# First batch's diagonal terms: one halving on VectorE and four rows added by TensorE; queries and keys loaded ahead of values; new orders on all engines

## The chip, the cores and the metric

The program runs on the 8 cores of one Trainium2 chip. Each core computes two of the sixteen batches (batch 0 and 1 below) and none waits for another. The metric is the device time of the slowest core, in microseconds (us). TensorE is called PE, VectorE DVE, ScalarE ACT, GpSimd POOL, SyncE SP.

## The reference

```python
q, k, v = (einsum('btm,hmd->bthd', x, w) for w in (w_aq, w_ak, w_av))   # 16 heads of 128, x is 16 x 128 x 256
q, k = rope(q), rope(k)
s = einsum('bihd,bjhd->bhij', q, k) / 128 - 1e30 * (i < j)
x = layernorm(x + einsum('bihd,hdm->bim', einsum('bhij,bjhd->bihd', softmax(s), v), w_ao))
# mixing along the channels: groups of 8 channels, convolution of all products of two context channels of a group
kv = einsum('bhil,bhjl->bijhl', ctx, ctx)
out = causal_convolution(kv, ssm_kernel) + kv * D
x = layernorm(x + einsum('bijhl,bhil->bjhl', out, x))
# eight experts, two chosen per token by sigmoid of the router's logits, and a shared expert
x = layernorm(x + shared(x) + sum_e expert_e(probs_e * x))
```

All is fp32. Where `x` is 128 tokens by 256 channels of one batch, the second step has for each channel j of a group of eight the sum over the eight i of out[i, j] * x[i].

## The kernel before

Each engine has a list of calls, written out by hand, which it goes through in order; semaphores hold it where its inputs or its buffers aren't ready. The order is everything: a call that waits holds back all that stands behind it on its engine.

**Split weights.** A product in fp32 takes PE two slow passes, so most operands are split in a high part (`set_hi`, a copy that rounds to fp32r) and a low part (`set_lo`, what is left over), and three fast products take the place of one (L410 to L412, L372 to L374). `set_hi` is on ACT or DVE, `set_lo` on DVE or POOL, and the two count up `parts_set`. q0a, k0a are the halves of the first group of heads that come first; v0a, v0b are the two blocks of its values' weights.

**Attention.** Four groups of four heads. `project_qk(n)`, n from 0 to 15, makes queries (even n) or keys (odd n) of two heads and both batches in one of two PSUM banks (12 products; of n = 0 and 1 the first half is plain fp32, L408). On DVE then `cross(n)`, `scale(n)`, `rotate(n)`; project_qk(n) waits for rotate(n - 2), whose bank it takes. `project_v(hg, b)` makes values, `copy_v` on ACT empties them; project_v(0, 0) is plain fp32 (L428) and needs no parts. Of a unit (heads, batch): `scores`, `mask_max` (DVE), `exp` (ACT), `invert` (DVE), `normalise_probs` (POOL), `turn_probs`, `copy_probs` (ACT), `mix`, `set_o_hi` (ACT), `set_o_lo` (DVE), `out_proj_hi`, `out_proj_lo`. Units 0 to 4 hold all of batch 0; 5, 6 and 7 are the rest of batch 1.

**Channel mixing.** `make_kv` (POOL) makes products of the context, `add_skip` (DVE) adds D to the Toeplitz matrices, `convolve` (PE) and `copy_y` (ACT) give y. When x1 of a batch is there (`add_x`, `moments_of`, `normalise_x1`), PE turns it (`turn_x1`, L529), DVE multiplies in `make_terms` (L1058, L1061): eight rows per block of 128 channels, in z. For batch 1 PE then adds: `put_x1` puts x1 in the bank (L535), `add_rows` transposes and adds eight rows per block (L544). For batch 0 DVE adds: `add_terms` 0 to 2 halve the rows three times (L1069), step 3 adds x1's own rows (L1072), `turn_u` transposes the sum (L553). Then `moments_of("x2")` (L1031), its rstd on POOL (L1350), `normalise_x2` (L1040), `turn_x2` (L559), `set_x2T_hi` (ACT, L820), `set_x2T_lo`.

**FFN.** `shared_gate_up`, `gate_up` (L565 to L569), router's choice on DVE, `silu` on ACT, `set_h`, `turn_h` (L610), `add_down_hi` and `add_down_lo` (L625, L631). Batch 0 leads, batch 1 follows between its steps.

SP issues all loads in one order; a load into a buffer in use waits for its last reader and holds back the later ones (q2, k2: L285 ff.; v2 for project_v(0, 1)). ACT issues one (v0a).

Of the kernel before, what the change touches and what calls it, by code (L numbers as in the profile page):

```python
# [9 lines left out]
ALU = mybir.AluOpType  # L10
# [52 lines left out]
H_ORDER = [(0, 0), (0, 1), (1, 0), (0, 2), (1, 1), (1, 2), (1, 3)]  # L63
# [80 lines left out]
def program(nc, d, out):  # L144
# [23 lines left out]
    for n, cols in [("s", SHARED_COLS)] + [(str(e), PAIR) for e in range(EXPERT_PAIRS)]:  # L168
# [76 lines left out]
    sum_added, x1_set, x1_turned, u_set, u_turned, x2_set, x2_turned, x2T_hi, x2T_lo, centred, out_set, rest_set = (semaphore(n) for n in (  # L245
        "sum_added", "x1_set", "x1_turned", "u_set", "u_turned", "x2_set", "x2_turned", "x2T_hi", "x2T_lo", "centred", "out_set", "rest_set"))
# [38 lines left out]
    with block:  # L285
        @block.sync
        def _(sp):
# [55 lines left out]
            load_toe(0)  # L343
            load("q2")
            load_toe(1)
            load("k2")
            load_ctx()
            load("o0")
            load("o1")
            load("q3")  # L350
            load("o2")
            load("k3")
            load("g0")
            load("g1")
            load("g2")
            load_toe(2)
            load("d0")
            load("gs")
            load("v3")
            load("d1")  # L360
            load_toe(3)
            load("g3")
# [7 lines left out]
        def _(pe):  # L370
# [166 lines left out]
            def add_rows(k):  # L537

                pe.wait_ge(term_set[1], 2 * k + 1)
                for r in range(TERMS):  # L540
                    if r == TERMS // 2:
                        pe.wait_ge(term_set[1], 2 * k + 2)
                    row = z[1][:, k, r].rearrange("p g c -> p (g c)")
                    mm = nc.tensor.matmul(ps_n[1][:, DIM + k * P:DIM + (k + 1) * P], row, ident, is_transpose=True, start=False,  # L544
                                          stop=k == BLK - 1 and r == TERMS - 1, skip_group_check=True)
                if k == BLK - 1:
                    mm.then_inc(u_turned, 1)

            def turn_u():

                pe.wait_ge(u_set, 1)
                for k in range(BLK):
                    mm = nc.tensor.transpose(ps_n[0][:, DIM + k * P:DIM + (k + 1) * P], z[0][:, k, 0].rearrange("p g c -> p (g c)"), ident)  # L553
                mm.then_inc(u_turned, 1)
# [92 lines left out]
            project_qk(6)  # L647
            scores(1)
            project_v(2, 0)
            project_qk(7)  # L650
            turn_probs(0)
            project_v(2, 1)
            project_qk(8)
            project_qk(9)
            mix(0)
            scores(2)
            convolve(1)
            project_qk(10)
            project_qk(11)
            convolve(0)  # L660
            turn_probs(1)
            project_qk(12)
            out_proj_hi(0)
            project_qk(13)
            scores(3)
            mix(1)
            project_qk(14)
            convolve(2)
            turn_probs(2)
            project_qk(15)  # L670
            out_proj_hi(1)
            out_proj_lo(0)
            out_proj_lo(1)
            mix(2)
            scores(4)
            out_proj_hi(2)
            turn_probs(3)
            scores(5)
            project_v(3, 0)
            mix(3)  # L680
            turn_probs(4)
            scores(6)
            out_proj_lo(2)
            convolve(3)
            mix(4)
            out_proj_hi(3)
            convolve(4)
            scores(7)
            turn_probs(5)
# [17 lines left out]
            out_proj_lo(7)  # L707
            turn_x2(0)
            shared_gate_up(0)
            gate_up(0, 0)  # L710
            turn_x1(1)
            put_x1()
            gate_up(0, 1)
            add_rows(0)
            gate_up(0, 2)
            add_rows(1)
# [3 lines left out]
            turn_x2(1)  # L720
            add_down_lo(0, 0)
            turn_h(0, 1)
            shared_gate_up(1)
            gate_up(1, 0)
            add_down_hi(0, 1)
            gate_up(1, 1)
            gate_up(1, 2)
            turn_h(1, 0)
            gate_up(1, 3)
            gate_up(1, 4)  # L730
            add_down_lo(0, 1)
            turn_h(0, 2)
            put_x2()
            turn_h(1, 1)
            add_down_hi(1, 0)
            add_down_hi(0, 2)
            add_down_lo(1, 0)
            add_down_lo(0, 2)
            add_down_hi(1, 1)
            turn_h(1, 2)  # L740
            add_down_lo(1, 1)
            turn_h(1, 3)
            add_down_hi(1, 2)
# [722 lines left out]
```

## Time and profile before

| | us |
|---|---|
| three runs | 116.7, 118.2, 129.12 (median 118.2) |
| the profiled execution | 118.27 |
| its span, slowest core (core 7) | 116.5 |
| spans of the eight cores | 113.8 to 116.5 |
| busy PE, DVE, ACT, POOL | 107.2, 88.5, 63.5, 54.4 |

Spans run from the first to the last instruction of a core; what lies around them makes the rest of the execution's time. PE is busy 92% of the span, DVE 76%. Busy time of PE counts a product until its modelled end, so a row of products overlaps and small waits can hide in it.

### The profile page before, as it was taken

To read this page: it belongs to the slowest core of one execution; us is meant where nothing else is said; L and a number is where in the kernel's file an instruction comes from. 1 tells how busy PE (TensorE), PEld (TensorE's weight loads), DVE (VectorE), ACT (ScalarE), POOL (GpSimd) and SP (SyncE) were. 2 spreads that over 40 slices of the span, in tenths; PEclk is the share of its full clock that TensorE was granted. 3 is DMA by queue.
4 is the path that set the end of the run, shared out by engine and by line. 5 is a ranking of instruction groups with operands and counts; after the bars stand their busy time and mean duration, and the time that the engine had idled before them with its cause. 6 is when DMAs were issued, how large, how long until landed. Compare 5 with 4: busy or idle time off the path is not lost.

```text
span 116.5 us, 2325 instructions; the slowest of 8 cores (113.8 to 116.5 us)
## 1 busy us (share of the span) xinstructions
PE 107.2 (92%) x814; PEld 97.8 (84%) x814; DVE 88.5 (76%) x239; ACT 63.5 (54%) x165; POOL 54.4 (47%) x43
## 2 busy tenths in 40 slices
PE   6969999999949999999999999979979999999950
PEld 6929888998949999999998999969858889889940
DVE  0049999699999899789579799669784976566571
ACT  4035729082359558999748986972316233454311
POOL 1001369977199998899953033250074009100020
PEclk9999999999999999999999999999999999999997
DMA  2999974989999951799760000000000000000011
GB/s 39 218 308 308 310 253 189 250 227 284 332 318 300 302 210 7 225 388 295 311 172 11 0 0 0 8 0 0 0 0 0 0 0 0 6 0 3 0 45 45
DMA packets 7770, 15.62 MB, mean 134 GB/s; under 512 B 592, under 2 KB 4432, under 8 KB 7760
## 3 DMA queue, kind: packets, MB, share of 16 engines
q1 hardware_dynamic: 7616, 15.23, 42.4%
q10 hardware_dynamic: 144, 0.26, 0.9%
q8 instruction: 6, 0.10, 0.4%
q14 instruction: 4, 0.03, 0.1%
HBM read 15.22 MB, written 0.26 MB: 133 GB/s over the span
## 4 chain that ended last, share of the span: by engine, by line
PE 66%; DMA 15%; DVE 7%; issue 3%; POOL 3%; ACT 2%; SPq 1%; POOLq 1%; DVEq 0%
DMA wk_raw<-in_k 10%; PE bank L443 6%; DMA wv_raw<-in_v0a 5%; PE bank L472 5%; PE bank L410 4%; PE bank L493 4%; PE bank L412 4%; PE bank L411 4%; PE bank L565 4%; PE bank L515 4%; PE bank L569 4%; PE bank L566 4%; PE bank L501 3%; PE bank L625 2%; PE bank L516 2%
## 5 line engine op out<-in xcount | busy, mean ns | idle before, releaser
L1331 POOL TENSOR_TENSOR prob<-prob,rinv 128x512 f32<-128x512 f32 x8 | 9.3, 1158 | 10.8 <-DVE rinv L1008 10.8
L1326 POOL TENSOR_TENSOR wq_lo<-wq_raw,wq_hi 128x1024 fp32r<-128x1024 f32 (+1 forms) x4 | 8.5, 2134 | 12.0 <-ACT wq_hi L757 11.2
L786 ACT ACTIVATE prob<-prob,nmax 128x128 f32<-128x128 f32 x32 | 12.5, 399 | 1.9 <-DVE nmax L1002 1.9
L976 DVE TENSOR_TENSOR crossed<-bank,tables 128x512 f32<-128x512 f32 x16 | 11.0, 687 | 2.7 <-PE bank L412 2.5
L1326 POOL TENSOR_TENSOR wk_lo<-wk_raw,wk_hi 128x1024 fp32r<-128x1024 f32 (+1 forms) x4 | 8.8, 2188 | 5.5 <-ACT wk_hi L757 5.5
L981 DVE TENSOR_TENSOR bank<-bank,tables 128x512 f32<-128x512 f32 x16 | 11.1, 695 | 0.3
L990 DVE TENSOR_TENSOR rot<-bank,crossed 128x512 f32<-128x512 f32 x16 | 10.9, 684 | 0.3
L410 PE MATMUL bank<-xT_hi,wk_hi 128*128 128x256 f32 x30 | 8.9, 297 | 1.5 <-POOL wk_lo L1326 1.5
L1350 POOL TENSOR_TENSOR rstd_x<-var_x,half_neg 128x1 f32<-128x1 f32 x4 | 2.2, 554 | 16.8 <-DVE var_x L1036 16.8
L472 PE MATMUL bank<-probT,v 128*128 128x128 f32 x64 | 8.7, 279 | 0.7 <-ACT probT L795 0.7
L443 PE MATMUL bank<-rot 64*128 64x128 f32 x128 | 9.3, 285 | 0.0
L493 PE MATMUL bank<-wo_both,oT_hi 128*128 128x256 f32 x64 | 9.3, 287 | 0.0
L410 PE MATMUL bank<-xT_hi,wq_hi 128*128 128x256 f32 x30 | 9.1, 302 | 0.0
L472 PEld LDWEIGHTS bank<-probT,v 128*128 128x128 f32 x64 | 7.9, 191 | 1.2 <-ACT probT L795 0.9
L1002 DVE CUSTOM_DVE_ANT_0 prob<-bank,consts 128x128 f32<-128x128 f32 x32 | 7.3, 284 | 1.9 <-PE bank L443 1.9
L443 PEld LDWEIGHTS bank<-rot 64*128 64x128 f32 x128 | 7.8, 187 | 1.0 <-issue 0.3
L412 PE MATMUL bank<-xT_lo,wk_hi 128*128 128x256 f32 x30 | 8.5, 283 | 0.0
L411 PE MATMUL bank<-xT_hi,wk_lo 128*128 128x256 f32 x30 | 8.5, 282 | 0.0
L411 PE MATMUL bank<-xT_hi,wq_lo 128*128 128x256 f32 x30 | 8.5, 282 | 0.0
L412 PE MATMUL bank<-xT_lo,wq_hi 128*128 128x256 f32 x30 | 8.5, 282 | 0.0
L493 PEld LDWEIGHTS bank<-wo_both,oT_hi 128*128 128x128 f32 x64 | 8.2, 189 | 0.1
L849 ACT ACTIVATE gate<-bank,probs 128x128 f32<-128x128 f32 x16 | 5.1, 370 | 5.4 <-DVE probs L1103 4.1
(143 smaller groups left out, 322.5 us busy)
## 6 DMA issues: line engine op xcount, KB each, us to landing
wo_raw<-in_o SPq DMA_DIRECT2D x4, 512.0 KB, 10.0
gu_raw<-in_g SPq DMA_DIRECT2D x4, 512.0 KB, 10.7
wv_raw<-in_v SPq DMA_DIRECT2D x3, 512.0 KB, 8.8
wq_raw<-in_q SPq DMA_DIRECT2D x3, 512.0 KB, 6.8
wk_raw<-in_k SPq DMA_DIRECT2D x3, 512.0 KB, 10.3
toe<-in_toe SPq DMA_DIRECT2D x2, 640.0 KB, 6.7
toe<-in_toe SPq DMA_DIRECT2D x2, 384.0 KB, 5.7
down_raw<-in_d SPq DMA_DIRECT2D x1, 640.0 KB, 10.6
```

Source lines behind the costliest of these rows:

```text
L410: nc.tensor.matmul(to, hi[:, k], x_hi[:, k], start=k == 0, stop=False)
L411: nc.tensor.matmul(to, lo[:, k], x_hi[:, k], start=False, stop=False)
L412: mm = nc.tensor.matmul(to, hi[:, k], x_lo[:, k], start=False, stop=k == BLK - 1)
L443: mm = nc.tensor.matmul(to, q, k, start=half == 0, stop=half == 1)
L472: mm = nc.tensor.matmul(ps_o[i][:, at], v[hg % RING][b][:, at], probT[i % 2][:, at], start=True, stop=True)
L493: nc.tensor.matmul(ps_r[b], oT[i % 2][0][:, j * P:(j + 1) * P], both[:, j, a], start=False, stop=False, skip_group_check=True)
L786: e = nc.scalar.activation(prob[i % 2][:, j], prob[i % 2][:, j], ACT.Exp, bias=nmax[i % 2][:, j:j + 1], scale=-1.0, accum_out=rsum[i % 2][ ...
L976: nc.vector.tensor_tensor(to, at, sines.unsqueeze(2).to_broadcast([P, 2, LOCAL, SEQ]), ALU.mult).then_inc(cross_set, 1)
L981: nc.vector.tensor_tensor(at, at, cos.unsqueeze(1).to_broadcast([P, 2 * LOCAL, SEQ]), ALU.mult).then_inc(scaled, 1)
L990: nc.vector.tensor_tensor(to, at, crossed[n % 2][:, ::-1], ALU.add).then_inc(rotated, 1)
L1326: nc.gpsimd.tensor_tensor(lo, raw, hi.bitcast(F32), ALU.subtract).then_inc(parts_set[name], 1)
L1331: nc.gpsimd.tensor_tensor(p, p, r, ALU.mult).then_inc(normed, 1)
```

## The change

1. Batch 0's terms: only the first halving stays on DVE (`add_terms()`); steps 1 to 3 and `turn_u` go. PE does `put_x1(0)` and adds the four remaining rows per block by transposes, `add_rows(0, 0)` and `add_rows(0, 1)`.
2. The start: q0a is loaded by ACT and v0a by SP; tables, k0a, q0b, consts, k0b, q1 come ahead of v0a and v0b. PE starts with project_qk(0) to (3), then project_v(0, 0). v0's high part goes from DVE to ACT, k0b's from ACT to DVE; the low parts of k1, v2, k2 go from POOL to DVE, that of v1 from DVE to POOL.
3. All lists are ordered anew.

```diff
@@ sync
             load_xT()
-            load("v0b")
-            load("q0a")
+            load_tables()
             load("k0a")
-            load_tables()
             load("q0b")
-            load("v1")
             load_consts()
             load("k0b")
             load("q1")
+            load("v0a")
+            load("v0b")
             load("k1")
-            load("v2")
-            load_x()
-            load_toe(0)
+            load("v1")
+            load("gs")
             load("q2")
             load_toe(1)
+            load_toe(0)
             load("k2")
+            load("v2")
             load_ctx()
             load("o0")
...
@@ tensor
-            def put_x1():
-                pe.wait_ge(x1_set, 2)
-                pe.wait_ge(p_copied, N)
-                nc.tensor.matmul(ps_n[1][:, DIM:], ident, x1[1], start=True, stop=False, skip_group_check=True)
+            def put_x1(b):
+                pe.wait_ge(x1_set, b + 1)
+                if b == 0:
+                    pe.wait_ge(rotated, HEADS)
+                else:
+                    pe.wait_ge(p_copied, N)
+                nc.tensor.matmul(ps_n[b][:, DIM:], ident, x1[b], start=True, stop=False, skip_group_check=True)
...
+            def add_rows(b, k):
+                if b == 0:
+                    pe.wait_ge(term_set[0], 5)
+                else:
+                    pe.wait_ge(term_set[1], 2 * k + 1)
+                rows = TERMS // 2 if b == 0 else TERMS
+                for r in range(rows):
...
-            def turn_u():
...
             wake()
-            project_v(0, 0)
             project_qk(0)
             project_qk(1)
-            project_v(0, 1)
             put_x()
             project_qk(2)
-            project_v(1, 0)
             project_qk(3)
-            project_v(1, 1)
+            project_v(0, 0)
             project_qk(4)
             scores(0)
             project_qk(5)
+            project_v(0, 1)
+            scores(1)
+            project_v(1, 0)
             project_qk(6)
...
             convolve(5)
+            turn_probs(6)
             turn_x1(0)
-            turn_probs(6)
-            mix(6)
             out_proj_hi(5)
             turn_probs(7)
             out_proj_lo(5)
+            put_x1(0)
+            mix(6)
+            mix(7)
+            add_rows(0, 0)
+            add_rows(0, 1)
             out_proj_hi(6)
-            mix(7)
-            turn_u()
+            out_proj_hi(7)
             out_proj_lo(6)
-            out_proj_hi(7)
+            turn_x2(0)
             out_proj_lo(7)
-            turn_x2(0)
             shared_gate_up(0)
...
@@ scalar
-            load("v0a")
+            load("q0a")
             set_xT_hi()
             set_hi("q0h")
+            set_minus()
+            set_hi("k0h")
+            set_hi("q0b")
+            set_hi("k1")
+            set_hi("v0")
+            set_hi("v1")
             copy_v(0, 0)
...
+            warm()
             set_x2T_hi(0)
-            warm()
...
@@ vector
-            def add_terms(step):
+            def add_terms():
+                dve.wait_ge(term_set[0], 4)
                 rows = z[0].rearrange("p k r g c -> p k r (g c)")
-                if step < 3:
...
+                n = TERMS // 2
+                nc.vector.tensor_tensor(rows[:, :, 0:n], rows[:, :, 0:n], rows[:, :, n:], ALU.add).then_inc(term_set[0], 1)
...
             set_pattern()
-            set_hi("v0")
             set_xT_lo()
             set_lo("q0h")
-            set_lo("v0")
+            cross(0)
             set_lo("k0h")
-            cross(0)
             scale(0)
+            rotate(0)
             cross(1)
-            rotate(0)
+            set_hi("k0b")
             scale(1)
-            set_lo("v1")
             rotate(1)
+            set_hi("q1")
             cross(2)
-            set_hi("q1")
             scale(2)
+            cross(3)
             rotate(2)
-            cross(3)
             scale(3)
             rotate(3)
+            set_lo("k1")
+            set_lo("v0")
             cross(4)
+            mask_max(0)
...
@@ gpsimd
             set_lo("q1")
-            set_lo("k1")
-            set_lo("v2")
+            set_lo("v1")
             set_lo("q2")
             normalise_probs(0)
-            set_lo("k2")
             make_kv(0)
...
```

## Rows read from the trace of the kernel before

**Rows 1.** The list of cores: span and mean granted clock.

```profile
core 3: 113.8 us, clock 0.989
...
core 7: 116.5 us, clock 0.994
```

**Rows 2.** Core 7 by stretch: busy PE, PEld, DVE, ACT, POOL (instructions), clock, DMA share, GB/s.

```profile
7.00:15.00 8.00, 8.00 (x44) 6.47 (x44) 7.38 (x11) 4.59 (x9) 1.60 (x2) 1.00 0.97 306
15.00:32.00 17.00, 16.91 (x129) 15.01 (x128) 15.60 (x35) 7.43 (x15) 12.08 (x7) 1.00 0.84 256
32.00:35.00 3.00, 1.53 (x13) 1.36 (x12) 3.00 (x11) 1.74 (x3) 3.00 (x2) 1.00 0.99 317
...
75.00:82.00 7.00, 6.32 (x51) 5.93 (x50) 5.85 (x12) 3.87 (x12) 1.59 (x2) 1.00 0.00 0
82.00:88.00 6.00, 5.14 (x39) 4.45 (x38) 4.60 (x13) 1.74 (x3) 2.83 (x2) 1.00 0.00 0
88.00:112.00 24.00, 24.00 (x161) 21.64 (x159) 16.11 (x54) 9.91 (x32) 4.58 (x5) 1.00 0.00 1
```

**Rows 3.** The chain that ended last: start, length on the chain, what.

```profile
45.60 0.94 PE bank L493 x8
...
80.31 1.23 DVE z L1069
...
83.71 0.45 PE bank L553 x2
...
90.14 0.43 PE bank L535 x2
...
91.97 0.87 PE bank L544 x8
```

**Rows 4.** PE's timeline, 77 to 88 us: start, length, line, tiles, [idle before <- releaser].

```profile
77.42 0.60 PE L457 MATMUL bank<-consts,prob 128*128 128x128 f32 x4
78.70 1.16 PE L472 MATMUL bank<-probT,v 128*128 128x128 f32 x8 [0.68 <-ACT probT L795]
...
87.35 0.36 PE L565 MATMUL bank<-gus_hi,x2T_hi 128*128 128x264 f32 x1 [0.56 <-ACT x2T_hi L820]
```

**Rows 5.** The timeline of DVE and POOL, 84 to 86 us.

```profile
84.18 0.43 DVE L1031 BATCH_NORM_STATS2 stats_x<-bank 128x6 f32<-128x256 f32 x1 [0.53 <-PE bank L553]
...
85.76 0.54 DVE L1040 TENSOR_SCALAR x<-bank,moments_x,rstd_x 128x256 f32<-128x256 f32 x1
```

**Rows 6.** The start: timelines, 6 to 20 us; last two rows: DMA issues, KB, us to landing.

```profile
6.69 0.62 ACT L774 CAST xT_hi<-xT_raw 128x512 fp32r<-128x512 f32 x1 [4.24 <-DMA xT_raw<-in_xT]
8.78 1.03 PE L408 MATMUL bank<-xT_raw,wq_raw 128*128 128x256 f32 x4
...
17.40 1.05 ACT L757 CAST wk_hi<-wk_raw 128x1024 fp32r<-128x1024 f32 x1
18.34 0.69 DVE L976 TENSOR_TENSOR crossed<-bank,tables 128x512 f32<-128x512 f32 x1
19.07 0.70 DVE L981 TENSOR_TENSOR bank<-bank,tables 128x512 f32<-128x512 f32 x1
...
wq_raw<-in_q SPq DMA_DIRECT2D x1, 512.0 KB, 9.7
wk_raw<-in_k SPq DMA_DIRECT2D x1, 512.0 KB, 10.3
```

**Rows 7.** POOL's and DVE's timelines at three places.

```profile
31.74 2.37 POOL L1326 TENSOR_TENSOR wk_lo<-wk_raw,wk_hi 128x1024 fp32r<-128x1024 f32 x1 [3.41 <-ACT wk_hi L757]
32.95 2.35 DVE L1019 SCALAR_TENSOR_TENSOR toe<-consts,toe 128x128 f32<-128x128 f32 x2
...
46.25 0.35 DVE L1019 SCALAR_TENSOR_TENSOR toe<-consts,toe 128x128 f32<-128x128 f32 x1
71.74 1.93 POOL L1331 TENSOR_TENSOR prob<-prob,rinv 128x512 f32<-128x512 f32 x1 [3.86 <-DVE rinv L1008]
77.04 1.04 POOL L1331 TENSOR_TENSOR prob<-prob,rinv 128x512 f32<-128x512 f32 x1 [0.61 <-DVE rinv L1008]
```

More of the change, by code:

```diff
@@ L646, in _ @@
             project_qk(5)
+            project_v(0, 1)
+            scores(1)
+            project_v(1, 0)
             project_qk(6)
-            scores(1)
+            project_qk(7)
+            project_v(1, 1)
+            turn_probs(0)
+            project_qk(8)
+            scores(2)
+            mix(0)
             project_v(2, 0)
-            project_qk(7)
-            turn_probs(0)
+            project_qk(9)
             project_v(2, 1)
[L653 to L656, printed above, removed]
+            project_qk(10)
             convolve(1)
-            project_qk(10)
             project_qk(11)
+            turn_probs(1)
             convolve(0)
-            turn_probs(1)
             project_qk(12)
+            mix(1)
+            scores(3)
             out_proj_hi(0)
             project_qk(13)
-            scores(3)
-            mix(1)
+            out_proj_lo(0)
             project_qk(14)
+            out_proj_hi(1)
+            project_qk(15)
+            turn_probs(2)
             convolve(2)
[L669 to L672, printed above, removed]
+            mix(2)
+            turn_probs(3)
             out_proj_lo(1)
-            mix(2)
             scores(4)
+            project_v(3, 0)
+            scores(5)
+            mix(3)
             out_proj_hi(2)
[L677 to L680, printed above, removed]
+            out_proj_hi(3)
+            scores(6)
             turn_probs(4)
-            scores(6)
             out_proj_lo(2)
             convolve(3)
+            turn_probs(5)
             mix(4)
-            out_proj_hi(3)
+            scores(7)
             convolve(4)
-            scores(7)
-            turn_probs(5)
             out_proj_hi(4)
@@ L720, in _ @@
             turn_x2(1)
+            turn_h(0, 1)
+            put_x2()
+            shared_gate_up(1)
             add_down_lo(0, 0)
-            turn_h(0, 1)
-            shared_gate_up(1)
             gate_up(1, 0)
-            add_down_hi(0, 1)
+            turn_h(0, 2)
             gate_up(1, 1)
@@ L1199, in _ @@
             scale(7)
+            add_skip(2)
             rotate(7)
-            mask_max(1)
+            add_skip(0)
+            set_lo("v2")
+            set_lo("k2")
+            cross(8)
+            invert(1)
+            scale(8)
             add_skip(5)
-            add_skip(4)
-            cross(8)
-            scale(8)
-            invert(1)
+            add_skip(3)
             rotate(8)
@@ L1210, in _ @@
             rotate(9)
-            mask_max(2)
+            add_skip(1)
             cross(10)
@@ L1215, in _ @@
             cross(11)
+            set_o_lo(0)
             scale(11)
-            set_o_lo(0)
             rotate(11)
+            mask_max(2)
             cross(12)
-            add_skip(7)
-            scale(12)
-            cross(13)
-            rotate(12)
-            invert(2)
-            mask_max(3)
-            add_skip(8)
-            scale(13)
-            cross(14)
-            rotate(13)
+            scale(12)
+            set_hi("v3")
+            invert(2)
+            rotate(12)
+            mask_max(3)
+            cross(13)
+            scale(13)
+            rotate(13)
+            cross(14)
+            set_o_lo(1)
+            add_skip(8)
+            add_skip(7)
+            invert(3)
+            cross(15)
             scale(14)
+            scale(15)
             rotate(14)
-            set_o_lo(1)
-            cross(15)
-            invert(3)
-            scale(15)
             rotate(15)
@@ L1297, in _ @@
             set_chosen(1, 1)
+            set_shared_h(1)
             set_probs(1)
[L1299 removed]
             set_h(1, 0)
@@ L1379, in _ @@
             normalise_probs(7)
+            set_lo("g0")
             set_rstd("x2", 0)
@@ L1382, in _ @@
             set_rstd("x1", 1)
+            set_lo("d0")
             set_rstd("x2", 1)
```

214 lines of the change are left out of this document (92 added, 122 removed).

## Prediction

> **What bounds the kernel now.** I read the views in this order. The list of cores first: the metric is the slowest core, here core 7 with a span of 116.5 us, while the quickest needs 113.8 [rows 1]. All that follows is of core 7. Its profiled run took 118.27 us, so 1.8 us lie outside the span; the median of the three runs shown is 118.2, so the sum can be made against 118.27 and read as one for the median.
>
> Then the busy time by stretch [rows 2]. TensorE (PE) is busy 16.91 of 17.00 us, later 24.00 of 24.00 us, at the full granted clock (1.00). It has a hole from 32 to 35 us (1.53 of 3.00) and two small ones from 75 to 88 us (6.32 of 7.00, 5.14 of 6.00). So PE's own list of products sets the end, and a change is worth what it takes from that list, plus what it takes from those holes, less what it opens. VectorE (DVE) is the second: 15.60 of 17.00 us from 15 to 32 us. Whoever lets PE wait for the rotation of queries and keys meets an engine with little room.
>
> Then what the holes are. The first is `project_qk(9)` waiting for the low part of k2, which GpSimd (POOL) began at 31.74 because the weights had landed late [rows 7]. In 75 to 88 us the chain goes over DVE [rows 3]: one halving 1.23 us, more additions, then PE's two transposes at 83.71. PE sat 0.68 us before `mix(6)` and 0.56 us before the shared expert's product, for the copy of the turned x2 [rows 4].
>
> **The change, part by part.**
>
> *Additions moved to PE.* Three DVE instructions go (128x512, 128x256, and the own term), and two transposes on PE. The row of eight transposes of this very kind is 0.87 us, 0.109 each, and `put_x1` of the second batch is 0.43 us [rows 3]. So PE gets 0.43 + 0.87 - 0.22 = **+1.08 us** of work that nothing hides, as PE is the bound.
>
> *The path to x2 of batch 0.* Before: halving ends at about 81.5, the statistics start at 84.18 [rows 3, 5]. After: eight transposes straight behind it, 81.5 + 0.1 + 0.87, so statistics may start near 82.6 to 83.2 (the later figure if PE is still in `mix(7)`). From the statistics' start to the end of the normalisation it was 84.18 to 86.30, 2.1 us [rows 5], and this stays. `turn_x2(0)` can then go at about 85.2. Between the rows and it PE now has `out_proj_hi(6)`, `out_proj_hi(7)`, `out_proj_lo(6)`: 0.94 + 0.94 + 0.47 = 2.35 us by the row of eight products [rows 3]. This matches to 0.1 us. `out_proj_lo(7)` now stands behind `turn_x2(0)` and covers the copy (0.47 us against the 0.56 seen).
>
> *Cover for `mix(6)`.* It waited for a copy of the turned probabilities. Now `out_proj_hi(5)`, `turn_probs(7)`, `out_proj_lo(5)` and `put_x1(0)` stand in between, about 2.3 us, and all their inputs are there.
>
> The holes are worth the idle 0.68 + 0.86 = 1.54 us [rows 2], and about 0.16 us for each of four drains (the pipeline empties: four transposes show 0.6 us where a dense row has 0.44), 2.2 us in all. I keep 0.2 for waits that stay. Tail: 1.08 - 2.2 + 0.2 = **-0.9 us**. Bounds: if all the waits stay, +1.1; if none does, -1.1.
>
> *The start.* `project_v(0, 0)` (four products, nearly 2 us) covered PE while the parts of xT and q0 were made. Now PE begins with `project_qk(0)`: its plain half takes four products (1.03 us of PE time, 0.86 start to start), its other half needs xT's copy (ScalarE at 6.69), then two DVE subtractions [rows 6]. With values off DVE's list the second one ends about 8.4 (7.31, when xT's copy is through, and 0.6 and 0.4 us for the two), where the plain half is over at 7.8: 0.6 us of wait. After this PE needs rotate(n-2) for project_qk(n), and nothing but `put_x` lies between the first four. One unit costs DVE three instructions with 0.73 us between dependent ones (18.34, 19.07) [rows 6], 2.1 us, against 12 x 0.118 = 1.4 us of PE. I walk it: cross(0) 9.6, scale(0) behind the low part of k0 10.6, rotate(0) to 12.0, so project_qk(2) at 12.0 instead of 11.3 (0.35 us of it under put_x's row); cross(1), the high part of k0b, scale(1), rotate(1) to 14.3; project_qk(3) at 14.5 where PE was free at 13.5. With 0.4 us before k0's second half this makes 2.5 us of waits by 16 us.
>
> What does it buy? The data of q0b, k0b and q1 come earlier, and the hole at 32 us goes. SyncE's queue no longer stands still for v2 ahead of q2 and k2: q2, two toe loads and k2 (2 MB) are issued from 16.3 on, when project_qk(3) is done, and at the 306 GB/s of 7 to 15 us [rows 2], behind what is still under way, k2 lands near 25 us. v2, ctx and o0 wait behind it for project_v(0, 1) at 23.1 (v2 was issued at 13.5) and land by 30; the first to want them is POOL's make_kv(0), which before ran at 34.1, when k2's low part was done [rows 7]. Followed queue by queue, PE has by 42.3 us the same set done as before by 42.4: six v, twelve qk, three scores, one mix, one convolution. So 2.5 us in, 0.6 of old small waits and 1.6 at 32 us out: **+0.3 us**, and I take +0.4. On a core that had no hole at 32 us, the loss is greater, but such a core is 1.3 to 2.7 us ahead of core 7 [rows 1]. Bounds: -1.6 (no wait at all in the start, and the hole gone) and +2.5 (every wait stays, and nothing is won back).
>
> *Splitting work handed about.* DVE gets k0b's high part and k1, v0, v2, k2's low parts, and loses v0's high part and v1's low part: about +2.7 us before rotate(15), by 1.23 us for a 1024-wide one [rows 3]. From 15 to 32 us alone it was idle 1.4 us [rows 2]. By my walk rotate(15) ends at 57.5, and `scores(4)` wants it at 57.9. Price 0, if the cover of 0.4 us holds. Late splits move too. g0's low part, 2.4 us on POOL, now starts behind normalise_probs(7) (78.08) and ends at 80.5; DVE's halving wants to start at 80.4, so 0.1 us at most, and PE is in `mix(7)` until about 82. d0's high part goes behind silu(0, 1), its low part to POOL at about 92.8 to 95.2, and add_down_hi(0, 0) wants it at about 95.6. ScalarE's `warm`, a table load, now runs ahead of x2T's copy, in a stretch where ScalarE was busy 3.87 of 7.00 and 1.74 of 6.00 us [rows 2]. The second batch's additions, the FFN and the close swap neighbours only; PE was busy 24.00 of 24.00 us in 88 to 112 [rows 2], so 0, with 0 to +0.5 as bounds.
>
> *DVE and POOL side by side.* Rows: POOL's product of 1.04 us took 1.93 at 71.74, starting while DVE ran a two-input subtraction in SBUF; two DVE additions of 0.35 each took 2.35 together at 32.95, while POOL was in its subtraction to 34.11 [rows 7]. So such a pair does not overlap: the later one waits. This leads to the second rival. The Trainium skill (SBUF — State Buffer, Who interferes with whom) has the rule: a DVE instruction with two SBUF inputs and a GpSimd instruction that reads SBUF exclude each other for the whole instruction; the trace agrees (1.93 against 1.04 us). By that rule the sum is rival B's wherever the two meet, and the forecast's wherever they miss each other.
>
> **Sum.** 118.27 - 0.9 + 0.4 = **117.8 us**.
>
> **The rivals.**
>
> *A, forecast, chance 0.42.* 117.8, its own range 116.9 to 118.5.
>
> *B, the low parts of k1 and v0 meet POOL's of v1; slower, chance 0.30.* DVE reaches set_lo(k1) right behind rotate(3), by my walk at 18.8 to 19.1. POOL starts v1's low part when ScalarE is through k1, v0 and v1 (1.05 us each). k1 now has 3.08 MB ahead of and with it, what q1 had (issued at 5.51, 9.7 us), so it lands at 15.2; v1 as k1 did, 6.17 + 10.3 = 16.5 [rows 6]. That gives POOL 18.3 to 20.7. It is there first by half a microsecond: k1's low part then ends at 21.9 instead of 20.0, or, where DVE is first, POOL slips in before v0's. project_qk(5) and project_v(0, 1) wait, and cross(4), mask_max(0) and exp(0) stand behind on DVE. Following PE through, 1.5 us stay (2.3 if both DVE instructions lose): 117.8 + 1.7 = 119.5. For it: the trace shows the exclusion. Against: the two times are estimates 0.5 us apart, and the cores' spans differ by 2.7 us [rows 1], mostly by when their first data land. It decides from DVE's being later than about 18.3 us on the slowest core.
>
> *C, DVE falls behind for good, chance 0.13.* B, and rotate(n) later never catches up, since DVE carries 2.7 us more: scores(4) waits as well, by 2.7 less the 1.4 us of idle time and the cover of 0.4, and the full 2.5 us of the start stay. 118.27 - 0.9 + 2.5 + 0.9 = 120.8.
>
> *D, the start costs nothing, chance 0.15.* The walk charges 2.5 us for waits; if DVE starts each unit sooner than I let it, the first four units hide and the hole at 32 us is pure gain: 118.27 - 0.9 - 1.6 = 115.8. For it: q0a, k0a and k0b land 1 to 3 us sooner. Against: 0.73 us three times per unit is a measured spacing, and two banks allow no more.
>
> That the holes of the tail stay and only the transposes are paid (+1.1 instead of -0.9, 119.8) is counted with B: it ends in the same place.
>
> **How the numbers follow.** The likeliest is 117.8. The range goes from D's near end to C's near end, 116.0 to 120.5, which leaves out about 2 in 10. A measurement of this kernel tells about 2% from no change (115.9, 120.6). Faster by more: D's half and a part of A's low end, 0.13. Slower by more: C and the top of B, 0.17. Within: 0.70.
>
> **What the profile would show.** Right if: PE's idle time from 75 to 88 us is under 0.5 us; the transposes of batch 0 are a row of eight at 0.11 us each, starting within 0.5 us of the halving's end; `turn_x2(0)` starts some 2.3 us after them; PE has waits of about 2.5 us between 7 and 16 us, all before rows of project_qk; nothing at 32 us. B shows as a low-part subtraction on DVE or POOL near 19 us with 2 us or more where 1.2 or 2.4 is its own. C shows as PE waits before `scores`. D as PE busy over 95% from 7 to 16 us. The forecast is wrong if a core other than the latest to get its data ends last, or if the granted clock falls below 1.00 after the first waits.

## The result, and the profile after

The changed kernel took 120.95 us in the median, the profiled execution 119.95. Over runs of both kernels side by side its time is 1.026 times that of before, 95% interval 1.017 to 1.035. This ratio, and all below, leave out executions with cores disturbed, mostly those of one die at a lower granted clock, such as before's 129.12. So the changed kernel is slower, by some 3 us (whether by more than 2% is not settled by the interval), and 120.95 lies just above the range of 116.0 to 120.5. The list of cores of the changed kernel, beside [rows 1]:

```profile
core 2: 114.2 us, clock 0.996
...
core 7: 118.2 us, clock 0.990
```

Core 7 again ends last. Its busy times by stretch (columns of [rows 2]):

```profile
7.00:15.00 8.00, 5.65 (x36) 4.44 (x35) 6.69 (x12) 1.42 (x4) 2.54 (x2) 1.00 0.99 311
15.00:32.00 17.00, 15.65 (x114) 13.02 (x113) 16.83 (x39) 9.19 (x17) 10.75 (x6) 1.00 0.76 239
32.00:35.00 3.00, 3.00 (x34) 2.75 (x32) 3.00 (x7) 2.46 (x10) 0.00 (x0) 1.00 0.77 232
75.00:82.00 7.00, 7.00 (x57) 6.71 (x56) 5.11 (x12) 4.59 (x18) 4.22 (x4) 1.00 0.01 2
82.00:88.00 6.00, 6.00 (x53) 5.90 (x52) 5.12 (x10) 3.03 (x6) 2.51 (x3) 1.00 0.00 0
88.00:112.00 24.00, 23.92 (x160) 21.44 (x159) 16.05 (x54) 10.19 (x31) 7.87 (x6) 1.00 0.00 1
```

The holes at 32 us and at 75 to 88 us are gone (7.00 and 6.00 where there were 6.32 and 5.14). But PE is busy only 5.65 of the 8 us from 7 on, and it has a hole of 1.35 us between 15 and 32 us. The clock is 1.00 in all six.

For a budget I cut the span at four products that both kernels have. The first convolution comes one `project_qk` (1.44 us, twelve rows of 0.12) later in the new order, so 1.44 is moved from the second line to the third:

| core 7, us | before | after | |
|---|---|---|---|
| start of the first real product | 6.99 | 6.47 | -0.5 |
| from there to the first convolution | 30.86 | 35.12 - 1.44 | +2.8 |
| to the shared expert's first product (batch 0) | 49.51 | 46.83 + 1.44 | -1.24 |
| to the last product | 24.61 | 25.22 | +0.61 |
| what follows | 4.53 | 4.52 | 0 |
| span | 116.5 | 118.2 | +1.7 |

The third line is the same within 0.02 us on six of the cores (on cores 0 and 1 it is 1.0 us longer, see below), the fourth on all eight. The first is where the data land: over the cores it was 5.1 to 7.0 us before (median 6.0) and is 5.0 to 6.5 here (median 5.7), so core 7's -0.5 lies within the scatter. The second is not: 30.9 to 33.7 us over the cores (1.44 taken off), where before had 29.4 to 30.9.

**The tail.** PE's and then DVE's timeline of the changed kernel, core 7 (start, length, line, tiles):

```profile
82.40 1.95 PE L472 MATMUL bank<-probT,v 128*128 128x128 f32 x16
84.18 1.04 PE L552 MATMUL bank<-consts,z 128*128 128x128 f32 x8
...
87.43 0.44 PE L560 MATMUL bank<-consts,x 128*128 128x128 f32 x2
87.62 0.71 PE L501 MATMUL bank<-wo_both,oT_lo 128*128 128x256 f32 x4
88.42 0.36 PE L566 MATMUL bank<-gus_hi,x2T_hi 128*128 128x264 f32 x1
```

```profile
82.82 1.23 DVE L1069 TENSOR_TENSOR z<-z 128x1024 f32<-128x1024 f32 x1
...
85.25 0.43 DVE L1032 BATCH_NORM_STATS2 stats_x<-bank 128x6 f32<-128x256 f32 x1
```

The eight transposes start 0.1 us behind the halving (82.82 + 1.23), the statistics right behind them, and `turn_x2(0)` follows at 87.43. That is 3.25 us after the row began and 2.46 after it ended at 84.97, where the prediction has 2.35 for PE's own list in between: two rows of `out_proj_hi` and one of `out_proj_lo`. Nothing waits. Only 0.24 us of wait are left before the shared expert's product.

**The start.** PE's rows with a wait on core 7 (in brackets idle time and releaser):

```profile
7.99 0.36 PE L410 MATMUL bank<-xT_hi,wq_hi 128*128 128x256 f32 x1 [0.42 <-DVE wq_lo L968]
...
10.96 0.35 PE L410 MATMUL bank<-xT_hi,wk_hi 128*128 128x256 f32 x1 [1.16 <-DVE wk_lo L968]
...
14.59 0.36 PE L410 MATMUL bank<-xT_hi,wk_hi 128*128 128x256 f32 x1 [0.69 <-POOL wk_lo L1322]
...
23.48 0.47 PE L372 MATMUL bank<-wv_hi,xT_hi 128*128 128x512 f32 x1 [1.35 <-issue]
```

From start to start, with the row's own spacing taken off, these are 0.58, 1.32, 0.85 and 1.50 us, and 0.24 more before project_qk(2). The last one is named "issue", but two subtractions explain it. DVE's rows, then POOL's:

```profile
9.69 1.13 DVE L968 TENSOR_TENSOR wk_lo<-wk_raw,wk_hi 128x256 fp32r<-128x256 f32 x1
...
18.84 1.22 DVE L968 TENSOR_TENSOR wk_lo<-wk_raw,wk_hi 128x1024 fp32r<-128x1024 f32 x1
19.97 3.41 DVE L968 TENSOR_TENSOR wv_lo<-wv_raw,wv_hi 128x1024 fp32r<-128x1024 f32 x1
```

```profile
9.27 1.26 POOL L1322 TENSOR_TENSOR wq_lo<-wq_raw,wq_hi 128x512 fp32r<-128x512 f32 x1 [8.44 <-ACT wq_hi L760]
...
19.10 3.19 POOL L1322 TENSOR_TENSOR wv_lo<-wv_raw,wv_hi 128x1024 fp32r<-128x1024 f32 x1 [1.61 <-ACT wv_hi L760]
```

POOL's v1 waits for DVE's k1 (its own 2.39 becomes 3.19) and then keeps DVE's v0 out: 3.41 us instead of 1.22, ended at 23.38; project_v(0, 1) goes at 23.48. This is rival B in its second form ("where DVE is first, POOL slips in before v0's"). It happened on cores 3, 4 and 7, each with 1.5 us of wait. There DVE came to v0's low part 0.13 to 0.87 us after POOL had begun v1's. On the five others it came 0.00 to 0.85 us before, POOL took 2.64 to 3.50 us, and PE waited for neither. By the Trainium skill (SBUF — State Buffer, Who interferes with whom) the later of two such instructions blocks fully; the trace agrees (POOL ended at 22.29, DVE 1.09 us later at 23.38, where 1.22 is its own). The same happened in small at 9.69: k0's low part took 1.13 where 0.42 is its own. The wait behind it was walked as 0.4 us and is 0.6 on cores without this meeting; here it was 1.32.

**A meeting at 39 us that I had not foreseen**, on cores 0 and 1. Core 0, DVE, then POOL:

```profile
39.04 2.19 DVE L1020 SCALAR_TENSOR_TENSOR toe<-consts,toe 128x128 f32<-128x128 f32 x1
```

```profile
38.69 2.39 POOL L1322 TENSOR_TENSOR wq_lo<-wq_raw,wq_hi 128x1024 fp32r<-128x1024 f32 x1 [2.05 <-ACT wq_hi L760]
```

`add_skip(1)`, 0.35 us by itself [rows 7], was held for 1.8 us; DVE's list behind it shifted, and six microseconds later PE waited 1.04 us before `scores(3)`. On core 1 it took 2.09 us, with the same wait of PE.

**The close.** PE on core 7, at the end, in the changed kernel and then in the one before:

```profile
112.29 0.48 PE L626 MATMUL bank<-down_both,hT_hi 128*128 128x256 f32 x2
...
113.33 0.47 PE L626 MATMUL bank<-down_both,hT_hi 128*128 128x256 f32 x2 [0.32 <-ACT hT_hi L863]
```

```profile
111.37 0.34 PE L631 MATMUL bank<-down_both,hT_lo 128*128 128x256 f32 x1
111.64 0.47 PE L625 MATMUL bank<-down_both,hT_hi 128*128 128x256 f32 x2
```

Start to start the changed kernel's rows hide waits of 0.28 and 0.57 us, on all eight cores. The last gate product stands later than before, so `silu(1, 4)`, `set_h(1, 4)`, `turn_h(1, 3)` and its copy are all late.

### The profile page after: what moved, and what is told of

Its sections match the earlier page's. It is cut to its first block, busy times and chain, and to the rows that moved or that the text cites. A ratio compares the mean times of both kernels' runs of the same rounds, so it can differ in the third digit from the quotient of the medians.

```text
span 118.2 us, 2339 instructions; the slowest of 8 cores (114.2 to 118.2 us)
## 1 busy us (share of the span) xinstructions
PE 108.3 (92%) x822; PEld 98.4 (83%) x822; DVE 90.8 (77%) x238; ACT 61.8 (52%) x163; POOL 53.5 (45%) x43
## 4 chain that ended last, share of the span: by engine, by line
PE 79%; DVE 6%; DMA 5%; issue 4%; POOL 2%; ACT 1%; POOLq 1%; DVEq 0%
PE bank L443 7%; PE bank L493 7%; PE bank L472 6%; PE bank L410 6%; PE bank L412 5%; PE bank L411 5%; DMA xT_raw<-in_xT 5%; PE bank L515 4%; PE bank L566 4%; PE bank L570 3%; PE bank L567 3%; PE bank L372 3%; PE bank L501 3%; PE bank L457 3%; PE bank L373 3%
## 5 line engine op out<-in xcount | busy, mean ns | idle before, releaser
L1327 POOL TENSOR_TENSOR prob<-prob,rinv 128x512 f32<-128x512 f32 x8 | 8.4, 1049 | 21.4 <-DVE rinv L1009 21.4
L798 ACT COPY probT<-bank 128x512 f32<-128x512 f32 x8 | 4.7, 587 | 6.7 <-PE bank L457 6.6
L410 PEld LDWEIGHTS bank<-xT_hi,wk_hi 128*128 128x128 f32 x30 | 5.7, 190 | 2.6 <-issue 1.5
```

The lines of the kernel that those rows point to most:

```text
L410: nc.tensor.matmul(to, hi[:, k], x_hi[:, k], start=k == 0, stop=False)
L1327: nc.gpsimd.tensor_tensor(p, p, r, ALU.mult).then_inc(normed, 1)
```

## The experiments

Theory: the tail gives what was said or more, and the start and the close eat it; of the start's loss, part is DVE and POOL meeting (B), part the order of the first units itself. Rivals: the loss is a price of the tail that shows elsewhere; the meetings cost nothing once PE's queue has absorbed them; the late units are an effect of where the data are. Ratios are to the kernel before, run on the same chip. "First units" is the time from first product to first convolution.

### The tail alone

The kernel before with only the new additions and the order around them (the moves of the neighbours are not shown).

```diff
 # tensor
 ...
+            put_x1(0)
             mix(6)
             mix(7)
-            turn_u()
+            add_rows(0, 0)
+            add_rows(0, 1)
 ...
 # vector
-            add_terms(0)
+            add_terms()
             set_o_lo(6)
-            add_terms(1)
-            add_terms(2)
-            add_terms(3)
```

> The kernel before, with the tail of the change alone: batch 0 halved once on DVE, put_x1(0) and eight transposes on PE, and the order of PE, ACT and DVE from turn_probs(6) to the shared expert as in the changed kernel; start, middle and close as before. Theory (the tail gives, the start and the close take): from the first convolution to the shared expert's first product 1.2 us less than before on every core (before 49.5), the rest of the trace unchanged, so 1.2 us faster than before, about 1%. Rival (the transposes on PE cost what they give back): no gain or up to 1.1 us slower.

Measured: 116.22 us, ratio 0.987 (0.979 to 0.995). First convolution to shared expert 48.26 us where before had 49.5, on every core: -1.24. From there to the end 24.86, +0.25, which is a wait of 0.19 before `turn_x1(1)`: DVE comes later to x1 of batch 1. The scatter of the start cannot make this, as the two stretches agree on all cores. The tail is a gain by itself, so the loss is elsewhere.

### The close, with three calls moved

```diff
 # tensor
             gate_up(1, 3)
+            gate_up(1, 4)
 ...
-            gate_up(1, 4)
 # vector
-            add_x2()
             set_h(1, 3)
-            moments_of("out", 0, o_tok[0])
             set_h(1, 4)
+            add_x2()
+            moments_of("out", 0, o_tok[0])
```

> The changed kernel with gate_up(1, 4) again right behind gate_up(1, 3) on PE, and set_h(1, 3), set_h(1, 4) ahead of the closing add_x2 on DVE; nothing else. Theory: the two waits of 0.28 and 0.57 us at the end of PE's list go, on all cores alike, and the stretch from the shared expert's first product to the last one goes from 25.2 to 24.6 us: 0.6 us faster than the changed kernel, still slower than before. Rival (these waits are only where the work ends anyhow, some other instruction waits instead): 25.2 stays.

Measured: 120.28 us, ratio 1.022 (1.012 to 1.032); shared expert to last product 25.6, longer than the 25.22. A miss. The product's inputs were early now, but DVE's last low parts stood behind the sum and the moments, and PE waited for those instead, 0.37 and 0.53 us:

```profile
112.47 0.38 PE L632 MATMUL bank<-down_both,hT_lo 128*128 128x256 f32 x1 [0.21 <-DVE hT_lo L1129]
...
113.55 0.39 PE L632 MATMUL bank<-down_both,hT_lo 128*128 128x256 f32 x1 [0.37 <-DVE hT_lo L1129]
```

### POOL's v1 held back until v0 is done

```diff
 # gpsimd, set_lo
                 pool.wait_ge(parts_set[name], 1)
+                if name == "v1":
+                    pool.wait_ge(parts_set["v0"], 2)
```

> The changed kernel, with one wait more: POOL begins v1's low part only when v0's low part (DVE) is done; no work is added or taken away. Theory (exclusion of the two engines; whoever is first blocks the other): no core shows v0's low part above 1.3 us nor the 1.5 us wait of PE before project_v(0, 1), so the late cores lose 1.5 us and the slowest core is 1 to 1.5 us quicker, although POOL starts later. Rival (the wait came from late data or from DVE having too much to do): project_v(0, 1) waits as long as before, and project_v(1, 0) waits besides, since v1's low part is later: slower.

Measured: 119.31 us, ratio 1.014 (1.007 to 1.022). The wait of 1.5 us is gone on all eight cores; on core 7:

```profile
17.10 1.22 DVE L968 TENSOR_TENSOR wk_lo<-wk_raw,wk_hi 128x1024 fp32r<-128x1024 f32 x1
18.23 1.22 DVE L968 TENSOR_TENSOR wv_lo<-wv_raw,wv_hi 128x1024 fp32r<-128x1024 f32 x1
```

By the trace this one wait on a semaphore gives back 1.5 us of PE on each core that had lost, which shows B's mechanism and its price. What it is worth in the total is less certain. The ratios differ by 1.2 points (the two intervals overlap by a little); but beside the kernel with three calls of the close moved, run on the same chip at 1.022 with a close 0.4 us longer, only some 0.5 us are left. The meeting with `add_skip(1)` came on core 6 here, with its 1.03 us.

### Queries first, in the kernel before

```diff
 # sync
             load_xT()
-            load("v0b")
-            load("q0a")
             load("k0a")
             load_tables()
+            load("v0a")
+            load("v0b")
 # scalar
-            load("v0a")
+            load("q0a")
 ...
 # tensor
-            project_v(0, 0)
             project_qk(0)
             project_qk(1)
+            project_v(0, 0)
 # vector
-            set_hi("v0")
             set_xT_lo()
             set_lo("q0h")
-            set_lo("v0")
             set_lo("k0h")
+            set_hi("v0")
             cross(0)
             scale(0)
+            set_lo("v0")
```

> The kernel before, with the first queries and keys ahead of the first values alone: ACT loads q0a, SP k0a and the tables ahead of v0a and v0b; PE does project_qk(0) and (1) ahead of project_v(0, 0); the high and low part of v0 stay on DVE but behind the parts of q0 and k0. The rest as before. Theory 1 (what costs in the start is that the four first units of queries and keys stand in a row with no values between, at DVE's pace of 2.1 us each): this kernel keeps the values in between and loses only the 0.6 us before the second half of project_qk(0) and some 0.5 more; the time is that of before to 1 us slower. Theory 2 (the loads' order is what costs): 2 us or more slower, like the changed kernel's start.

Measured: 118.4 to 120.9 us in four runs (before, on the same chip, 117.2 to 118.6). First units 30.4 to 32.1 us (before 29.4 to 30.9), 1.1 more in the median over the cores. That is between the two theories. One wait stands on all eight cores, 1.6 us or more; on core 7:

```profile
13.86 0.47 PE L372 MATMUL bank<-wv_hi,xT_hi 128*128 128x512 f32 x1 [1.43 <-DVE wv_lo L967]
```

`set_lo("v0")` writes over the raw weights, so it must wait for the plain product `project_v(0, 0)` to have read them. If that product moves behind two units, v0's low part moves too, and behind it what DVE has in its queue. In the changed kernel the product stands behind four units and is through at 17.98 on core 7, so v0's low part could not come before, near where v1's meets it.

### The close of before, on the changed kernel

All lists from `turn_x2(1)` on in the old order (most of it is not shown).

```diff
-H_ORDER = [(0, 0), (0, 1), (0, 2), (1, 0), (1, 1), (1, 2), (1, 3)]
+H_ORDER = [(0, 0), (0, 1), (1, 0), (0, 2), (1, 1), (1, 2), (1, 3)]
 ...
 # vector, the end of it
+            set_h(1, 3)
             set_hT_lo(0, 2)
-            set_hT_lo(1, 0)
             set_hT_lo(1, 1)
             add_x2()
-            set_h(1, 3)
-            moments_of("out", 0, o_tok[0])
             set_h(1, 4)
+            moments_of("out", 0, o_tok[0])
```

> The changed kernel, with all lists from turn_x2(1) on in the order of the kernel before (PE, ACT from set_x2T_hi(1), DVE from moments_of("x2", 1), H_ORDER). Theory 1, the 0.6 us that the close costs are an effect of its own new order: shared expert's first product to last product falls from 25.2 back to 24.6 to 24.9 on all cores, no PE wait over 0.2 us before add_down of (1, 2) and (1, 3); the ratio to before falls by 0.005 against the changed kernel, to about 1.02. Theory 2, the close is late because what comes ahead of it (the additions on PE, the late low parts of g0 and d0) leaves DVE and ACT late: it stays at 25.1 to 25.3.

Measured: shared expert to last product 24.60 us on all eight cores. So the 0.61 us belong to the close's own order; which of its moves costs them is not shown (moving three of its calls, above, did not give them back). But the time was 121.24 us, ratio 1.035 (1.023 to 1.046), not 1.02. In this kernel's profiled run the meetings fell worse: on six of eight cores DVE lost to POOL at 18 us (three in the changed kernel's). On core 2 it lost twice, DVE's rows:

```profile
18.26 3.15 DVE L968 TENSOR_TENSOR wk_lo<-wk_raw,wk_hi 128x1024 fp32r<-128x1024 f32 x1
21.34 3.40 DVE L968 TENSOR_TENSOR wv_lo<-wv_raw,wv_hi 128x1024 fp32r<-128x1024 f32 x1
```

PE waited 1.80 us before project_qk(5) and 1.76 before project_v(0, 1), and this core's span was 118.9. The start was not touched in this kernel: 0.6 us gained in the close, more lost in the start to how the engines happened to meet. The intervals of 1.026 and 1.035 overlap, so no more should be read from the totals.

### The close of before, and both meetings apart

As the last kernel, with v1 held back as above, and

```diff
 # vector
             add_skip(0)
+            add_skip(1)
             set_lo("v2")
 ...
             rotate(9)
-            add_skip(1)
```

> As the run with the close of before, and POOL starts v1's low part only after v0's, and add_skip(1) stands right behind add_skip(0). Theory 1, the two meetings are what makes the slow cores slow: no PE wait over 0.5 us before project_v(0, 1) or scores(3) on any core, spans of all cores within 114 to 116.5, ratio about 1.005; what is left over e1 is the start's own +1. Theory 2, meetings only move to other pairs of instructions: the long waits show elsewhere, ratio over 1.012.

Measured: 118.55 us, ratio 1.015 (1.009 to 1.021), spans 113.7 to 116.0. As theory 1 has it, no wait over 0.5 us at the two places on any core, and the tail and close stretches are 46.8 and 24.6 on all. The ratio stayed above the 1.005 that I gave, and above the 1.012 that theory 2 had as its mark: three cores (1.25 to 1.45 us) showed the small meeting at 8.7 us. It had not moved there, as core 7 of the changed kernel and four cores of the kernel with the close of before had it too. Core 0, DVE, where 0.42 is its own:

```profile
8.70 1.45 DVE L968 TENSOR_TENSOR wk_lo<-wk_raw,wk_hi 128x256 fp32r<-128x256 f32 x1
```

with 1.64 us of PE before the second half of project_qk(1). Core 4 had the same meeting and the same wait, and first units of 33.28 us; core 0 had 34.44. There the granted clock was 0.50 (1.2 GHz) from 12 to 15 us, after PE had stood idle from 8.8 to 10.3; on core 4 it stayed at 1.00. That the wait brought the lower clock about is not shown. The clock is no part of the changed kernel's profiled loss, since there the clock was 1.00 in this stretch on all cores.

### Two copies from DVE to ACT

```diff
 # scalar
             set_hi("q0b")
+            set_hi("k0b")
+            set_hi("q1")
             set_hi("k1")
 # vector: both calls go
```

> As e6_no_meetings, and the high parts of k0b and q1 are made on ACT (behind q0b's) and not on DVE between the rotations. Theory 1, DVE's pace in the first rotations makes the 2.5 us of waits in 7 to 16 us: they fall by 0.6 to 0.9 us and the time by as much (ratio about 0.998). Theory 2, the chain of three instructions with its spacing and two banks makes them: within 0.2 us of e6_no_meetings. It would be slower if ACT's later high parts (k1, v0, v1, each 0.9 to 1.7 us later) hold project_qk(3) and project_v(0, 1).

Measured: 118.04 us, ratio 1.010 (1.003 to 1.017), an interval that overlaps the last one. The wait before project_qk(3) fell from 0.85 to 0.52 us; the median of the first units over the cores from 33.3 to 32.8. The sign of theory 1, at half its size or a little more: DVE's pace is part of it. That the rest is the chain itself (project, cross, scale, rotate, two banks) is an argument, not shown.

### The tail alone, gate_up(0, 1) moved

```diff
             gate_up(0, 0)
+            gate_up(0, 1)
             turn_x1(1)
             put_x1(1)
-            gate_up(0, 1)
             add_rows(1, 0)
```

> The kernel before with the additions of batch 0 on PE and nothing of the new start or close, and gate_up(0, 1) ahead of turn_x1(1). Theory 1, the 0.19 us before turn_x1(1) goes: 0.1 to 0.3 us less than the tail alone (ratio 0.985 to 0.989 to before). Theory 2, the wait only moves to put_x1 or add_rows of batch 1: 0.987 to 0.990, the same as the tail alone.

A miss. There is no ratio of this kernel, but its stretches speak: on cores 2 to 7 the one behind the shared expert is 25.9 us, 1.0 more than the tail alone. Core 2:

```profile
88.22 1.26 PE L552 MATMUL bank<-consts,z 128*128 128x128 f32 x8 [0.35 <-DVE z L1061]
89.78 0.47 PE L566 MATMUL bank<-gu_hi,x2T_hi 128*128 128x512 f32 x1 [0.30 <-DVE h L1114]
```

The wait of 0.19 went, and two of 0.51 and 0.46 us took its place: the terms' rows were wanted before DVE had them, and then a gate product stood waiting for DVE's h.

### Three meetings apart

As the kernel with two copies on ACT, and POOL begins q0b's low part when k0's is done.

```diff
+                if name == "q0b":
+                    pool.wait_ge(parts_set["k0h"], 2)
```

> As e7_casts_to_act, and POOL begins q0b's low part only when k0's on DVE is done. Theory 1, this third meeting (k0's low part took 1.1 to 1.45 us instead of 0.42 on three cores of e7_casts_to_act, and PE waited 1.3 to 1.6 us before the second half of project_qk(1)) still sets the slowest core of many runs: no such wait over 0.7 us on any core, time 0.3 to 0.7 us less (ratio about 1.005). Theory 2, q0b's low part is then late for project_qk(2) and the wait moves there, so within 0.2 us of e7_casts_to_act, and only the order of values first takes it away.

Measured, in eleven runs: 118.28 us, ratio 1.0025 (0.9985 to 1.0064). k0's low part takes 0.42 us on all eight cores, and PE waits at most 0.61 for it. On cores 1 and 7 q0b's low part was late for project_qk(2), 1.16 and 1.23 us. That looks like theory 2, but it is not the new wait: on core 1 k0's low part ended at 8.50, and POOL began q0b's at 9.40, when its high part was through, because the weights had landed late (ACT started on them at 8.70). Core 1 of the kernel with the two copies on ACT, which lacks this edit, waited 1.46 us at the same place. The expectation counts three cores of that kernel with k0's low part held; the trace has two, 1.44 and 1.09 us, and a third with 0.57. The intervals of this ratio and of 1.010 overlap; how much the third wait is worth is not settled. What is: with two waits on semaphores, one `add_skip` and two copies moved and the old close, the changed kernel comes from 1.026 to no measurable difference. Core 5 of this run shows the next thing: a copy on ACT behind q2's high part, whose weights landed late.

```profile
24.44 0.47 PE L372 MATMUL bank<-wv_hi,xT_hi 128*128 128x512 f32 x1 [0.83 <-ACT v L784]
```

### All but the start, and the tail alone again

The tail alone, with the changed kernel's order between the two x2:

```diff
 # tensor
             gate_up(0, 0)
+            gate_up(0, 1)
             turn_x1(1)
             put_x1(1)
-            gate_up(0, 1)
-            add_rows(1, 0)
             gate_up(0, 2)
+            add_rows(1, 0)
             add_rows(1, 1)
 # vector
-            normalise_x1(1)
             choose(0)
-            make_terms(1, 0)
+            set_shared_h(0)
+            normalise_x1(1)
             float_choice(0)
 ...
             set_probs(0)
+            make_terms(1, 0)
             make_terms(1, 1)
```

> The start and the close of the kernel before, with the additions of batch 0 on PE and the changed kernel's order from the first batch's x2 to the second's (PE: gate_up(0, 1) ahead of turn_x1(1), gate_up(0, 2) ahead of add_rows(1, 0); DVE: choice and shared h ahead of normalise_x1(1)). Theory 1, the 0.25 us that the tail alone lost behind the shared expert goes: 24.6 there, ratio to before 0.983 to 0.987. Theory 2, it stays at 24.8 to 24.9 and the ratio is that of the tail alone, 0.985 to 0.99. Against both: 25.9 as with only gate_up(0, 1) moved.

> The tail alone once more, beside the others on one chip: 24.86 us from the shared expert's first product to the last, ratio to before 0.985 to 0.99. By the theory that the start and the close are the whole loss, the ratio of e9_three_meetings_apart to this is the start's price with its meetings taken out: 1.2 to 1.8 us.

Measured: 0.991 (0.987 to 0.995) with the new order between, 0.993 (0.988 to 0.999) for the tail alone. Behind the shared expert the first has 24.6 us on all cores, the second 24.83 to 24.87, as the first time. So the changed kernel's order between the two x2 is worth its 0.25 us, and the version that keeps it, with the start and the close of before, is the best that was found, though its total cannot be told from the tail alone's. Beside three meetings apart, 1.0025, the tail alone's 0.993 is 0.9 points or 1.1 us; I had given 1.2 to 1.8. By the stretches, the median of the first units over the cores is 31.3 us (1.44 taken off) against 30.1, 1.2 more.

One core of the tail alone, run again, shows that a meeting does not need the new start. On core 0 an `add_skip` at 52.07 took 2.39 us beside POOL's low part of the output weights, begun at 51.97, and PE waited 2.9 us before a convolution. Its stretch from the first convolution to the shared expert was 51.25 us, where the other seven cores, and all eight in the first run of the same kernel, had 48.26.

## Why the prediction was wrong

It said 117.8 and no change; it is slower by 2.6%. Against the profiled execution (119.95), the sum misses 2.15 us: 2.4 too little for the start, 0.6 for the close, 0.3 the other way in the tail, and 0.5 from data that came sooner, which lies within their scatter over the cores, so luck. The median execution lies another 1.0 us higher and has no trace. In most of the executions another core ended last, with up to 119.3 us; more or worse meetings are a likely reason, as where core 2 lost twice, but this is not shown.

- **Additions moved to PE, and the path to x2: right.** Eight transposes in a row behind the halving, nothing that waits for the statistics, and the 0.2 kept for small waits is the 0.24 before the shared expert. The size was -1.24 for -0.9; where the other 0.3 comes from was not traced. `turn_x2(0)` came 2.46 us after the row's end for the 2.35 worked out; the sign given, 2.3 after the transposes, is not right from their start (3.25).
- **The start, +0.4: the step that failed.** It stands for waits of 2.5 less what is won back, and puts the meeting of DVE and POOL at nothing. The walk's places were right and nearly its sum: 2.5 us of waits between 7 and 16 us were forecast, 2.99 came, the surplus being k0's low part behind POOL (1.13 for 0.42), which stood in the walk as 0.4. The hole at 32 us did go (1.6 us), and of the 0.6 of old small waits that I took back, core 7 had shown only some 0.3. With B's 1.5 us this makes 2.6 of the 2.8. What was wrong was to leave B out of the likeliest case: it had 0.30, with the right instructions, the right spot (19 us) and the right price (1.5 us of PE). Holding POOL back took just this wait away.
- **The judgement on B.** I compared two arrival times half a microsecond apart on one core and gave the odds of that. But the metric is the slowest of eight cores, and how far DVE came behind POOL differed between them by 1.7 us (from 0.85 ahead to 0.87 behind). So some core lost in each of the three profiled runs without the added wait: three, five and six of eight. On the slowest core the walk had DVE at 18.8 to 19.1, past the 18.3 that it named as deciding (18.84 measured), so B had to be the likeliest there.
- **"Splitting work handed about: price 0": wrong on cores 0 and 1.** I had looked for covers in PE's queue only and not for what DVE's small instructions meet: `add_skip(1)` beside q3's low part, 1.04 us before `scores(3)`. Not on the slowest core in this profile; cores 0 and 1 ended at 116.3 and 116.0. The list of what DVE gets is also off: v0's low part was there before, and v3's high part is missing. By the lines of the trace (1.22 us for a low part, 0.69 and 0.42 us for the high ones) the sum is +2.9 where +2.7 was given, so nothing hangs on it.
- **"The FFN and the close swap neighbours only, 0": wrong, +0.61 on every core.** The bounds of 0 to +0.5 fell short too. That PE was busy 24.00 of 24.00 us [rows 2] says nothing of how near its inputs are; the last steps of batch 1 are a chain PE, ACT, DVE, PE, ACT, DVE with little slack, and `gate_up(1, 4)` was moved past several rows. With the old close the loss was gone on all cores; with three calls moved it was not (25.6).
- **C, D:** neither. No wait before `scores` on core 7, and PE was busy 5.65 of 8 us in the start, far from D.

What stays open: the start with its meetings apart still costs 1.1 to 1.2 us beside the tail alone. Part of it is the first units' chain on DVE, as moving two copies showed; a wait for one late transfer on single cores is another. They were not taken apart further.

## What to carry to other kernels

Where two engines exclude each other, work out not who comes first but how far apart they come, and set that against the spread of arrival over all cores: if it is less, price the collision as the likeliest case, since the slowest core decides. Here a wait on a semaphore between the two was cheaper than leaving it to luck. And a reordering at the end of a kernel has a price even where the bounding engine shows no idle time: count the slack of the last chain before calling it a swap of neighbours.

## What the runs showed that was not expected

- A queue of two on DVE loses to one waiting on POOL. DVE's k1 and v0 low parts follow each other without a gap (the next starts 1.13 us after the last). If POOL was at its subtraction before DVE's second one began, POOL went in between, also when it was only 0.06 us ahead: in the kernel with the three calls of the close moved, core 5, POOL 18.17, DVE 18.23, and DVE took 3.41. At 18.20 against 18.05 (core 1 of the changed kernel) DVE took 1.22 and POOL 3.35.
- The loser can be the short one: an `add_skip` of 0.35 us took 2.19, and a low part of 0.42 took 1.45. The first stood beside a POOL instruction of 2.39 us, the second beside one of 1.26. DVE's queue behind it pays, and in the tail alone, without the new start, one such meeting cost its core 2.9 us of PE.
- The same kernel's start varied by 4.9 us between cores of one run (first units 32.1 to 37.1 us in the kernel with the old close), with its tail and close the same to 0.03 us. Most of that spread is the two meetings of its slowest core (1.80 and 1.76 us of PE).
- The same wait of 1.64 us in the start left the granted clock at 1.00 on one core and was followed by 0.50 for some 3 us on another, 1.2 us more in the first units.
